# An audio tower of two layers: weighing four heads together over column groups, and key scores over 32 rows

## The diff under test

First layer: `weigh` runs only in every fourth slot, one slot after the fourth head's own, and there weighs four heads. Its loop has the key tile outside and the head inside, so that neighbouring matmuls write to different groups of 32 partitions of bank 6. Probabilities have five buffers (two more tiles of SBUF). The number of matmuls and their shapes are the same.

Second layer: queries and keys of four heads are copied together from PSUM by one ScalarE instruction into `qks`. The scores of a head contract over its own 32 partitions only, so the zeroed key copies, their memsets, the VectorE copies and the semaphores for them are gone.

```diff
-        probs0 = [pT[:, 0, :, :], pT[:, 1, :, :], v1bf[:, 0:NT * SP].rearrange("p (t n) -> p t n", t=NT)]
+        pT4 = sb("pT4", [P, 2, NT, SP])
+        probs0 = [pT[:, 0, :, :], pT[:, 1, :, :], v1bf[:, 0:NT * SP].rearrange("p (t n) -> p t n", t=NT),
+                  pT4[:, 0, :, :], pT4[:, 1, :, :]]
...
-        LEAD, QUEUE, PROBS = 7, 2, 3
+        LEAD, QUEUE, PROBS, TOGETHER = 7, 2, 5, 4
...
                 def weigh(x):
-                    if not 0 <= x < HEADS_ALL:
+                    if x % TOGETHER or not TOGETHER <= x <= HEADS_ALL:
                         return
-                    b, h = divmod(x, H)
-                    pe.wait_ge(s_exp, NT * (x + 1))
+                    some = range(x - TOGETHER, x)
+                    b, h = divmod(some[0], H)
+                    pe.wait_ge(s_exp, NT * x)
                     if h == 0:
                         pe.wait_ge(s_vc, 2 * (b + 1))
-                    if x % QUAD == 0 and x:
-                        pe.wait_ge(s_oc, x // QUAD)
-                    r = 32 * (x % QUAD)
+                    if some[0] % QUAD == 0 and some[0]:
+                        pe.wait_ge(s_oc, some[0] // QUAD)
                     for t in range(NT):
                         n = P if t < NT - 1 else LAST
-                        mm = pe.matmul(ps[r:r + 32, 6, 0:SP], v0s[b % 2][0:n, t, h, :],
-                                       probs0[x % PROBS][0:n, t, :], start=(t == 0), stop=(t == NT - 1))
-                    mm.then_inc(s_pv, 1)
+                        for y in some:
+                            r = 32 * (y % QUAD)
+                            mm = pe.matmul(ps[r:r + 32, 6, 0:SP], v0s[b % 2][0:n, t, y % H, :],
+                                           probs0[y % PROBS][0:n, t, :], start=(t == 0), stop=(t == NT - 1))
+                            if t == NT - 1:
+                                mm.then_inc(s_pv, 1)
...
-                        weigh(x - 1)
+                        weigh(x)
...
-        kzs = [x.rearrange("p (h n) -> p h n", h=H) for x in (
-            bigb[:, 0:H * HQ], wide[:, 4 * NJ * HQ:4 * NJ * HQ + H * HQ])]
-        qTs = [in_pT[:, i * 4 * HQ:(i + 1) * 4 * HQ].rearrange("p (g n) -> p g n", g=4) for i in range(2)]
+        qks = [bigb[:, i * 8 * HQ:(i + 1) * 8 * HQ].rearrange("p (g s n) -> p g s n", g=4, s=2) for i in range(2)]
...
-                    pe.wait_ge(s_gA, 3 * (4 * b + g) + 3)
-                    pe.wait_ge(s_gD, 2 * (4 * b + g) + 2)
+                    pe.wait_ge(s_gA, 4 * b + g + 1)
+                    r = 32 * (h % QUAD)
...
-                        pe.matmul(ps[0:HP, SCORED[j], 0:HQ], qTs[b % 2][:, g, j * HP:(j + 1) * HP],
-                                  kzs[b % 2][:, h, :], start=True, stop=True).then_inc(s_u1, 1)
+                        pe.matmul(ps[0:HP, SCORED[j], 0:HQ], qks[b % 2][r:r + 32, g, 0, j * HP:(j + 1) * HP],
+                                  qks[b % 2][r:r + 32, g, 1, :], start=True, stop=True).then_inc(s_u1, 1)
...
-                    act.copy(qTs[q % 2][:, g, :], spare_bf(n, P, HQ)).then_inc(s_gA, 1)
-                    for i in range(2, QUAD):
-                        r = 32 * i
-                        act.copy(kzs[q % 2][r:r + 32, QUAD * g + i, :],
-                                        spare_bf(n, P, 2 * HQ)[r:r + 32, HQ:2 * HQ]).then_inc(s_gA, 1)
+                    act.copy(qks[q % 2][:, g, :, :].rearrange("p s n -> p (s n)"), spare_bf(n, P, 2 * HQ)
+                             ).then_inc(s_gA, 1)
...
-                for kz in kzs:
-                    pool.memset(kz, 0.0).then_inc(s_kz, 1)
...
-                def columns(q, g):
-                    n = made(q, f"st{g}")
-                    dve.wait_ge(s_gA, 3 * (4 * q + g) + 1)
-                    for i in range(2):
-                        r = 32 * i
-                        dve.tensor_copy(kzs[q % 2][r:r + 32, QUAD * g + i, :],
-                                               spare_bf(n, P, 2 * HQ)[r:r + 32, HQ:2 * HQ]).then_inc(s_gD, 1)
```

More of the change, by code:

```diff
@@ L245, in audio_tower @@
         in_pT = pT[:, :, :, :].rearrange("p a t n -> p (a t n)").bitcast(BF16)
-        qT1 = in_pT[:, 0:4 * HQ].rearrange("p (g n) -> p g n", g=4)
         v1 = sb("v1", [P, NJ, H, P], BF16)
         v1b = sb("v1b", [P, NJ, H, P], BF16)
-        kz = big[:, :, :, :, :].rearrange("p a h s d -> p (a h s d)")[:, 0:H * HQ].rearrange(
-            "p (h n) -> p h n", h=H)
         p1 = qr[0:HP, :, :, :].rearrange("p a t n -> p (a t n)").bitcast(BF16)[:, 0:2 * NJ * HQ].rearrange(
@@ L1211, in audio_tower @@
             "s_cinA", "s_cinD", "s_cv", "s_xs", "s_v1c", "s_q1c", "s_q1w", "s_q1r"))
-        s_kz, s_sq, s_sk, s_sv, s_gA, s_gD = (sem(n) for n in ("s_kz", "s_sq", "s_sk", "s_sv", "s_gA", "s_gD"))
+        s_sq, s_sk, s_sv, s_gA = (sem(n) for n in ("s_sq", "s_sk", "s_sv", "s_gA"))
         s_u1, s_rnd, s_max1, s_exp1, s_pk, s_pc, s_pv1, s_oc1 = (sem(n) for n in (
@@ L1245, in emptied @@
             for g in range(4):
-                at[f"st{g}"] = ((s_gA, 3 * (4 * seq + g) + 3), (s_gD, 2 * (4 * seq + g) + 2))
+                at[f"st{g}"] = ((s_gA, 4 * seq + g + 1),)
             return at[name]
@@ L1580, in beside @@
                     if slot == 13 and here(q):
-                        act.wait_ge(s_kz, 2)
                         columns(q, 0)
@@ L1823, in beside @@
                         place(r)
[L1824 to L1829, removed]
                     if at == 14 and here(m):
@@ L1832, in beside @@
                         statistics(hin, m, stat, mv, s_st2, s_mv2)
-                    if at == 15 and here(q):
-                        columns(q, 3)
                     if at == 15 and here(m):
```

## What the kernel has to compute

```python
# x: (8, 375, 128) -> h: (8, 371, 256)
h = L0_tok(x)                                   # 5-tap window, ReLU, affine
h = h + L0_attn(layernorm(h))                   # 16 heads of 16, float32, RoPE, banded mask
h = h + L0_ffn(layernorm(h))                    # 4 experts, one per token
h = h + L1_attn(layernorm(h))                   # conv, then 16 heads of 16 in bfloat16
h = h + L1_ffn(layernorm(h))                    # 32 experts, 4 per token, capacity 256

# L0_attn, per sequence and head
scores = einsum('bhsd,bhtd->bhst', q, k) * D ** -0.5
scores = where(attend, scores, -1e30)
out = einsum('bhst,bhtd->bhsd', softmax(scores), v)

# L1_attn, per sequence and head; q, k, v in bfloat16
scores = einsum('bhqd,bhkd->bhqk', q, k) / scale
o = einsum('bhqk,bhkd->bhqd', softmax(scores), v)
```

## Baseline

| | |
|---|---|
| time, median of 3 | 1914.94 us (1909.71 to 1915.07) |
| time of the profiled execution | 1911.54 us |
| its span | 1909.5 us |
| PE busy | 1515.0 us (79%) |
| PEld busy (weight loads) | 1020.6 us (53%) |
| DVE busy | 1079.5 us (57%) |
| ACT busy | 828.5 us (43%) |
| POOL busy | 349.5 us (18%) |

### One profiled run, no edit

One profiled execution on the slowest core, in us unless ns is written; L12 is line 12 of the kernel. 1 busy time (PEld: TensorE's weight loads), 2 busy tenths in 40 slices (PEclk: granted clock), 3 DMA queues, 4 the chain that ended last, 5 costly groups with the idle time before them and its releaser, 6 DMA issues. The chain is left out here.

```text
span 1909.5 us, 25499 instructions
## 1 busy us (share of the span) xinstructions
PE 1515.0 (79%) x8844; PEld 1020.6 (53%) x8844; DVE 1079.5 (57%) x2445; ACT 828.5 (43%) x1770; POOL 349.5 (18%) x382
## 2 busy tenths in 40 slices
PE   4799999999999999449999338877877887727930
PEld 3555555555555554238888225655655655516830
DVE  5555555555555544123323226888789889824768
ACT  1244443444444453112222038878768778602300
POOL 0000001010000000044553300021221122233630
PEclk8899999999999999769999659988988988868975
DMA  4000000000000011033331012132223213008957
GB/s 147 1 6 28 17 28 18 28 17 28 17 28 17 24 40 40 16 127 102 128 112 57 17 32 57 37 94 71 73 93 79 73 51 102 22 15 267 299 183 240
DMA packets 140873, 135.05 MB, mean 71 GB/s; under 512 B 58945, under 2 KB 124934, under 8 KB 138569
## 3 DMA queue, kind: packets, MB, share of 16 engines
q1 hardware_dynamic: 125244, 88.46, 16.1%
q0 software_dynamic: 14928, 40.40, 6.3%
q10 hardware_dynamic: 576, 4.58, 0.6%
HBM read 78.89 MB, written 62.96 MB: 74 GB/s over the span
## 5 line engine op out<-in xcount | busy, mean ns | idle before, releaser
L754 DVE TENSOR_REDUCE negm<-ps 128x3 f32<-128x1113 f32 x128 | 168.6, 1318 | 183.5 <-PE ps L488 183.5
L640 ACT ACTIVATE pT<-ps 128x384 f32<-128x384 f32 x258 | 117.5, 490 | 224.9 <-PE ps L507 224.4
L1528 ACT ACTIVATE wide<-wide,negm 124x371 bf16<-124x371 bf16 x384 | 208.8, 637 | 3.3 <-DVE negm L1631 3.2
L1518 ACT CAST wide<-ps 124x372 bf16<-124x372 f32 x384 | 156.8, 494 | 49.3 <-PE ps L1363 48.6
L1631 DVE TENSOR_REDUCE negm<-wide 124x3 f32<-124x1113 bf16 x128 | 167.2, 1307 | 3.8 <-ACT wide L1518 3.6
L505 PE MATMUL ps<-wide 99*128 99x384 bf16 x384 | 126.5, 331 | 2.3 <-ACT pT L640 1.7
L1376 PE MATMUL ps<-cb,wide 124*124 124x124 bf16 (+1 forms) x1152 | 107.2, 238 | 17.6 <-DVE qr L1642 11.2
L1376 PEld LDWEIGHTS ps<-cb,wide 124*124 124x124 bf16 (+1 forms) x1152 | 96.3, 150 | 42.4 <-DVE qr L1642 23.6
L380 POOL DMA_INDIRECT slots<-xg,slotu x96 | 95.4, 993 | 97.0 <-DVE slotu L1737 69.3
L485 PE MATMUL ps<-wide 96*128 96x371 bf16 x384 | 104.6, 323 | 6.6 <-DVE negm L754 6.6
L1029 PE MATMUL ps<-wt,big 128*128 128x256 f32 x480 | 105.9, 379 | 0.0
(11 more groups left out here) (311 smaller groups left out, 3114.8 us busy)
## 6 DMA issues: line engine op xcount, KB each, us to landing
wide<-parts SPq DMA_DIRECT2D x23, 640.0 KB, 5.1
wide<-w_expert SPq DMA_DIRECT2D x32, 384.0 KB, 3.9
slots<-cin SPq DMA_DIRECT2D x8, 1060.0 KB, 5.5
big<-slots SPq DMA_DIRECT2D x32, 265.0 KB, 4.4
parts<-zero SPq DMA_DIRECT2D x32, 256.0 KB
raw<-qkv_flat SPq DMA_DIRECT2D x24, 184.5 KB
halves<-xg SPq DMA_DIRECT2D x8, 512.0 KB
parts<-zero SPq DMA_DIRECT2D x32, 115.0 KB
```

The source lines that it names most:

```text
L640: act.activation(probs0[x % PROBS][:, t, :], ps[:, 3 + c % 2, 0:SP], ACT.Exp, scale=SCALE).then_inc(s_exp, 1)
L754: dve.tensor_reduce(negm[:, :, h], ps[:, 0:3, 0:S], AX, ALU.max, negate=True).then_inc(s_max, 1)
L1518: act.copy(rounded[:, x % 2, j, :], ps[0:HP, SCORED[j], 0:HQ]).then_inc(s_rnd, 1)
L1528: act.activation(probs[:, x % 2, j, 0:S], rounded[:, x % 2, j, 0:S], ACT.Exp, bias=negm[0:HP, j, x % H:x % H + 1], scale=1.0).then_inc(s_e ...
```

## Measured

The kernel now needs 7.2% less time.

| | before | after |
|---|---|---|
| time, median | 1914.94 us | 1776.03 us (1773.82 to 1778.33) |
| ratio to before | | 0.9281 (95% interval 0.9261 to 0.9301) |
| span of the profiled execution | 1909.5 us | 1774.9 us |
| PE busy | 1515.0 us | 1381.2 us |
| DVE busy | 1079.5 us | 1051.4 us |

What follows compares the result with a forecast made beforehand. The prediction took TensorE to bound the first layer: 122 us less weighing minus 35 us new idle time gives 87 us, plus 8 us net from the second layer. So 1915 - 87 - 8 = 1820 us, range 1765 to 1868.

Steps and rivals of the forecast that it cites:

- What bounds the first layer: First layer: TensorE sets the pace, busy 540.88 of 550 us at full clock; scores, exponentials and maxima wait for it.
- how far the strips overlap: First-layer weighing: only one record's second half overlaps the next's first; four heads take 4.4 us, removing 122 us of TensorE time.
- The case of all strips at once: First-layer weighing: all four strips run together, about 2.3 us per four heads; time falls to about 1770 us.
- new idle time: First layer: waits for exponentials and the maximum that weighing had covered open up, taking back 35 us.
- the predicted block: First layer: weighing four heads together, with strips only partly overlapping, takes 4.4 us instead of 8.2 us.
- copies worth about 21 us: Second layer: removed copies save 19 us on ScalarE and 22 us on VectorE, about half of which bounds anything.
- the 32-row matmuls costing 13: Second-layer scores: 0.1 us lost on each side of 32-row blocks, 26 us of TensorE over 128 heads, half on the path.
- 8 us net: Second layer: gain from removed copies less the cost of 32-row scores between full-height matmuls, 8 us.
- The copy of double width: Second layer: one copy of 471 ns doubles in width, to about 0.8 us, an estimate.
- The slower case: Strips do not overlap, waits open by 35 us, 32-row switches cost 26 us: about 1940 us; slower given 0.05.

## Afterwards

### Why the time fell within the predicted range, and which steps failed

**The main cause of the 138.9 us is that four weighing matmuls with 32 columns each run side by side in four strips of the array.** One head's weighing held TensorE for 2.05 us before, and four heads hold it for 2.07 us after. With the first layer's part of the change alone the kernel took 1787.69 us, 126.7 us less than before. With the same twelve matmuls, slots and buffers but three in a row to each strip, the block took 4.08 us and the kernel 1839.26 us, 63.2 us more than the changed kernel, where 32 times the longer block makes 64 us.

**What bounds the first layer: right.** The prediction had TensorE set the pace (busy for 540.88 of 550 us), so that its work counts in full. The runs agree: 2.01 us more weighing per block in the same slot, 64 us in all, cost 63.2 us.

**The failed step: how far the strips overlap.** The prediction said that order is kept, that the second record of a float32 matmul waits in its strip and the next head's matmul queues behind it, so that four heads take 4.4 us, "not a quarter". They took 2.07 us: this term of the sum was twice too large. All four first records start within 0.02 us and all four second records 0.35 us later. With two heads together, two took 2.06 us. A second record did not hold up the next head, and with three matmuls in a row to each strip even a whole matmul that waited for its strip was passed by: one head's third tile started at 313.83, after the next head's first at 313.19. So the removed TensorE time was 32 x (8.20 - 2.07) = 196 us, not 122. The case of all strips at once had been priced at about 1770 us, beside the forecast; it came, at 1776.

The Trainium skill, "TensorE: Matmul & The Clock Gate", section "The mechanism", has matmuls start and end strictly in program order. By that rule the kernel with three matmuls in a row to each strip would start the third head's first tile only after the third tiles of the heads before; the trace differs, and the measurement decides. Its section "Measured speedup vs the span model" states 2.38 times for three column strips; here four strips gave 8.20 / 2.07 = 3.96 times.

**A second failed step, new idle time: right in kind, half in size.** The prediction took 35 us for the waits that weighing had covered, and nothing for the clock. Of the 196 us of TensorE time 126.7 us arrived, and 69 us did not. From the first to the last weighing (683.7 us before, 554.7 us now) TensorE idles 63 us where it idled 13, so 50 us are waits; the rest, about 20 us, goes with the granted clock of 0.96 where it was 1.00. In the whole run TensorE waits 28.0 us before the scores for VectorE's maximum and about 24 us before the shifted scores for ScalarE's exponentials. The prediction looked for the waits in slots with little other work; the longest, 2.68 us, come six times, once in a sequence, where VectorE begins a maximum late, behind other work; right behind one of them the granted clock is 0.50. With the maximum taken over half of the keys the kernel takes 1753.49 us, 22.5 us less: VectorE is a part of the new bound.

The 35 us fail for the predicted block as well. The nearest to it is the kernel with three matmuls in a row to each strip, 4.08 us for four heads in one slot: it removes 32 x (8.20 - 4.08) = 132 us of TensorE time and is 63 us faster than the kernel with the second layer's part alone (1839.26 against 1902.25 us), so 69 us are lost there too. Weighing two heads at a time in every second slot removes 131 us and is 99 us faster (1802.87 us), so only about 31 us are lost.

**The two errors offset each other in part.** Forecast for the first layer were 122 - 35 = 87 us; measured were 196 - 69 = 127 us. That is why 1820 us was only 44 us too high, and that the range held the time is in part luck.

**Second layer: net right, both terms too small.** The prediction had copies worth about 21 us, the 32-row matmuls costing 13, and 8 us net. The second layer's part alone brought 12.1 us. The 32-row scores alone, with all the copies kept, cost 22.3 us (1937.31 against 1914.98 us), so what was removed is worth 34.4 us. The TensorE time that 32-row blocks lose was sized well, 0.23 us per head and 29 us in all where 26 had been forecast. The prediction had left out the clock: between the first and the last scores the granted clock fell from 0.88 to 0.80 with 32-row scores in the kernel before, TensorE was busy 60 us longer in place of 26 (42 us of it filled idle time), and the transposes went from a mean of 238 to 254 ns. The copy of double width took 783 ns where about 0.8 us had been estimated.

**The slower case did not come.** It needed strips that do not overlap at all.

The Trainium skill, "TensorEngine Tiling (Array Packing)", section "Key Properties", says that a change of tiling mode drains TensorE. The trace agrees: behind a block of strips the next weights load at 312.82, 0.41 us after the start of the block's last record (0.48 us long), with 0.62 us without a weight load before it.

### What to carry to other kernels

Where TensorE sets the pace and its matmuls use 32 columns, put matmuls of different strips next to each other, tile outside and strip inside: here this made four heads as cheap as one, while three in a row to one strip took twice as long (4.08 us). Ask then in which slots TensorE now waits: 4.1 us of weighing per four heads cost 63.2 us over the best order in one slot, but only 26.8 us when spread over two, one of which had idle time. A contraction cut to its 32 real rows saves no matmul time (316 ns against 321) and costs at its edges, 22.3 us by itself here; its worth lies in the copies it makes needless.

### What the runs showed of the hardware that was not expected

- Four float32 matmuls with 128 rows, 32 columns and 384 moving columns ran side by side in 2.07 us for three tiles each, against 2.05 us for one alone; both records of each overlapped.
- With three matmuls in a row to each strip, the next strip's first matmul started about 0.67 us after the one before had begun, ahead of one matmul earlier in the program that was waiting for its strip, and never ahead of two; four strips then took 4.08 us.
- With scores over 32 rows in place of 128, and nothing else changed, the granted clock between the first and the last scores was 0.80 in place of 0.88, with TensorE busy for 480.53 us of 541.4 where it had been for 420.49 of 523.1. Why was not shown.
- A wait of 2.68 us before the scores stood right ahead of a stretch with a granted clock of 0.50; where the waits at the same place were 1.06 us, the clock stayed at 1.00.
